# Order of work in an attention group: self scores first, context units projected in pairs

**Profile.** How to read it: one execution, slowest core, us unless ns; L and a number is a source line. 1 busy time by engine, 2 the same in 40 slices (tenths; PEclk the granted TensorE clock), 3 DMA queues, 4 the chain that set the end, 5 groups by cost and what they waited for, 6 DMA issues and landing times. The chain is left out here.

```text
span 393.0 us, 6962 instructions; the slowest of 8 cores (389.9 to 393.0 us)
## 1 busy us (share of the span) xinstructions
PE 367.0 (93%) x2608; PEld 341.1 (87%) x2608; DVE 276.9 (70%) x607; ACT 249.0 (63%) x450; POOL 228.6 (58%) x220
## 2 busy tenths in 40 slices
PE   7989999999977897899999999999999999988894
PEld 7889998988876896799899999999999999977763
DVE  3658759697878999589578579569569566563654
ACT  3655453644319547877877777778978978575031
POOL 2757576585823856576576586486585556642130
PEclk9999999999999998999999999999999999999998
DMA  7942836310014006007007006010510310010000
GB/s 214 272 161 86 230 122 163 107 30 25 2 33 142 1 2 213 2 1 268 1 16 254 0 11 258 3 50 5 213 54 5 133 49 8 2 39 16 0 2 13
DMA packets 6944, 31.47 MB, mean 80 GB/s; under 512 B 1280, under 2 KB 1536, under 8 KB 4736
## 3 DMA queue, kind: packets, MB, share of 16 engines
q1 hardware_dynamic: 6912, 31.04, 24.7%
HBM read 30.90 MB, written 0.13 MB: 79 GB/s over the span
## 5 line engine op out<-in xcount | busy, mean ns | idle before, releaser
L147 PE MATMUL b_slot<-wb_hi,ctx_features_hi 128*128 128x256 f32 (+1 forms) x200 | 59.7, 298 | 1.0 <-PEq L179 1.0
L148 PE MATMUL b_slot<-wb_lo,ctx_features_hi 128*128 128x256 f32 (+1 forms) x200 | 56.3, 282 | 0.0
L149 PE MATMUL b_slot<-wb_hi,ctx_features_lo 128*128 128x256 f32 (+1 forms) x200 | 56.0, 280 | 0.0
L843 POOL TENSOR_TENSOR wb_lo<-wb_raw,wb_hi 128x512 fp32r<-128x512 f32 (+1 forms) x16 | 39.0, 2434 | 13.1 <-DVE q_lo L1428 7.8
L1440 DVE TENSOR_REDUCE mxp<-b_slot 128x1 f32<-128x800 f32 (+1 forms) x32 | 30.9, 985 | 14.0 <-PE b_slot L149 14.0
L1222 ACT ACTIVATE probs_cross<-b_slot,mxx 128x800 f32<-128x800 f32 (+1 forms) x32 | 29.5, 926 | 14.3 <-DVE mxx L1444 13.9
L147 PEld LDWEIGHTS b_slot<-wb_hi,ctx_features_hi 128*128 128x128 f32 (+1 forms) x200 | 36.8, 184 | 1.7 <-issue 1.2
L148 PEld LDWEIGHTS b_slot<-wb_lo,ctx_features_hi 128*128 128x128 f32 (+1 forms) x200 | 36.8, 184 | 0.7
L149 PEld LDWEIGHTS b_slot<-wb_hi,ctx_features_lo 128*128 128x128 f32 (+1 forms) x200 | 36.9, 185 | 0.0
L1046 POOL TENSOR_TENSOR rx<-ssq,neg_half 128x5 f32<-128x5 f32 (+2 forms) x16 | 22.0, 1374 | 23.5 <-DVE ssq L1350 23.0
L1137 ACT ACTIVATE kx_sq<-b_slot 128x512 f32<-128x512 f32 (+1 forms) x31 | 16.0, 516 | 29.1 <-PE b_slot L149 29.0
(11 more groups left out here) (360 smaller groups left out, 1194.4 us busy)
## 6 DMA issues: line engine op xcount, KB each, us to landing
wb_raw<-dram_w_group SPq DMA_DIRECT2D x8, 1024.0 KB, 9.5
wp_raw<-dram_w_proj SPq DMA_DIRECT2D x8, 512.0 KB, 4.5
key_rows<-dram_abc_vg SPq DMA_DIRECT2D x3, 1024.0 KB, 7.9
sqk_raw<-dram_abc_sqk SPq DMA_DIRECT2D x3, 768.0 KB, 5.6
wo_raw<-dram_abc_wo SPq DMA_DIRECT2D x4, 512.0 KB, 4.6
ff_raw<-dram_w_gate SPq DMA_DIRECT2D x2, 1024.0 KB, 7.5
ff_raw<-dram_w_up SPq DMA_DIRECT2D x2, 1024.0 KB, 6.9
ff_raw<-dram_w_down SPq DMA_DIRECT2D x2, 1024.0 KB, 7.1
```

Source lines behind the costliest of these rows:

```text
L147: pe.matmul(out, lh, rh, start=first, stop=False, **kw)
L148: pe.matmul(out, lh, rl, start=False, stop=False, **kw)
L149: return pe.matmul(out, ll, rh, start=False, stop=last, **kw)
L843: pool.tensor_tensor(wb["w"][1][:, :, heads], wb["raw"][g % 2][:, :, heads], wb["w"][0][:, :, heads].bitcast(F32), ALU.subtract).then_inc( ...
```

**Starting point.**

| what | value |
|---|---|
| median of 3 runs (lowest to highest) | 396.08 us (394.72 to 396.13) |
| profiled execution, its own time | 395.01 us |
| its span, slowest core (all cores) | 393.0 us (389.9 to 393.0) |
| granted TensorE clock of the cores | 0.991 to 0.999 |
| TensorE busy | 367.0 us, 93% |
| VectorE / ScalarE / GpSimd busy | 276.9 / 249.0 / 228.6 us |

**Task.**

```python
        def _div_clamp_fp8(x, scale):
            y = jnp.clip(x.astype(jnp.float32) / scale, -FP8_MAX, FP8_MAX)
            y = y.astype(jnp.bfloat16).astype(jnp.float32)
            return _fp8_roundtrip(y)
        def _fp8_linear_pertensor(x, wq, w_scale, in_scale):
            xq = _div_clamp_fp8(x, in_scale)
            return jnp.einsum('bsi,oi->bso', xq * in_scale, wq) * w_scale
...
        def _gqa(q, k, v):
            scale = 1.0 / np.sqrt(q.shape[-1])
            scores = jnp.einsum('bsghd,btgd->bghst', q, k) * scale
            p = jax.nn.softmax(scores, axis=-1)
            return jnp.einsum('bghst,btgd->bsghd', p, v)
        b, s, _ = hidden_states.shape
        sc = cond.shape[1]
        d = qln_w.shape[0]
        nh = wq.shape[0] // d
        g = wk.shape[0] // d
        hpg = nh // g
        ln_out = _ln(hidden_states, ln_w, ln_b)
        q = _fp8_linear_pertensor(ln_out, wq, wq_scale, q_in_scale).reshape(b, s, g, hpg, d)
        q = _ln(q, qln_w, qln_b)
        k = _fp8_linear_pertensor(ln_out, wk, wk_scale, k_in_scale).reshape(b, s, g, d)
        k = _ln(k, kln_w, kln_b)
        v = _fp8_linear_pertensor(ln_out, wv, wv_scale, v_in_scale).reshape(b, s, g, d)
        core = _gqa(q, k, v).reshape(b, s, nh * d)
        qx = _fp8_linear_pertensor(ln_out, wqx, wqx_scale, qx_in_scale).reshape(b, s, g, hpg, d)
        qx = _ln(qx, qxln_w, qxln_b)
        kvx = jnp.einsum('bsi,oi->bso', cond, w_kv_x)
        kx, vx = jnp.split(kvx, 2, axis=-1)
        kx = _ln(kx.reshape(b, sc, g, d), kxln_w, kxln_b)
        vx = vx.reshape(b, sc, g, d)
        xout = _gqa(qx, kx, vx).reshape(b, s, nh * d)
        cat = jnp.concatenate([core, xout], axis=-1)
        catq = _div_clamp_fp8(cat, proj_smooth)
        return jnp.einsum('bsi,oi->bso', catq, wproj) * (proj_in_scale * proj_w_scale)
...
    x = _layernorm(x + _L0_attn_ref(x, ...), axis=-1)
    x = _layernorm(x + _L0_xattn_ref(x, ctx_2048, ...), axis=-1)
    x = _layernorm(x + _L0_ffn_ref(x, ...), axis=-1)
    return x
```

**Modification.** Three orders are rearranged, the same operations stay. On TensorE the self scores of a group go ahead of its first cross scores; X 1 goes ahead of T 0, so that T 0 and T 1 stand together; and X 3 goes ahead of the first value product, directly behind X 2. ScalarE's list follows (X 1, T 0, T 1, output weights, X 2, X 3, and only then the clipping of a feed-forward weight), and so does the list that gives out the PSUM places: X 1 and T 0 change places.

```diff
--- before.py
+++ after.py
@@ -935,9 +935,9 @@
             if g == FF_SUMMED:
                 small("TOT")
             order.append((("OX", g), 3))
-            big("T", g, 0)
             if project:
                 big("X", f, 1)
+            big("T", g, 0)
             big("T", g, 1)
             if project:
                 big("X", f, 2), small("X", f, 3)
@@ -1320,14 +1320,14 @@
                 inputs_copied(f)
                 x_drained(f, 0)
                 sums_copied(g)
+                x_drained(f, 1)
                 probs_copied(g, 0)
+                probs_copied(g, 1)
                 output_weights(g)
-                x_drained(f, 1)
-                probs_copied(g, 1)
+                x_drained(f, 2)
+                x_drained(f, 3)
                 if FF_FIRST_ROUND <= g < FF_FIRST_ROUND + FF_WEIGHTS - 1:
                     ternary_clipped(g - FF_FIRST_ROUND)
-                x_drained(f, 2)
-                x_drained(f, 3)
                 if f + 1 < GROUPS:
                     high_group(act, wb, f + 1, "ctx")
                 x_turned(f, 0)
@@ -1808,8 +1808,8 @@
                 if g == 1:
                     probs_turned(0, 2)
                     probs_turned(0, 3)
+                self_scores(g)
                 scores(g, 0, 0)
-                self_scores(g)
                 scores(g, 0, 1)
                 cross_values(g - 1, 2)
                 scores(g, 1, 0)
@@ -1825,16 +1825,16 @@
                 x_projected(f, 0)
                 projected(g - 1)
                 sums_spread(g)
+                x_projected(f, 1)
                 probs_turned(g, 0)
-                x_projected(f, 1)
                 if g == FF_SUMMED:
                     sl.wait_free(pe, "TOT")
                     pe.wait_ge(s["ff_abs"], 3)
                     sl.filled(pe.matmul(at("TOT")[:, 0, 0:3], const["ones"][:], wsum[:, 0:3], start=True, stop=True), "TOT")
                 probs_turned(g, 1)
                 x_projected(f, 2)
+                x_projected(f, 3)
                 cross_values(g, 0)
-                x_projected(f, 3)
                 x_turned(f, 0)
                 qk_turned(f)
                 cross_values(g, 1)
```

**After the run.** The kernel now needs 3.1% more time.

The changed kernel takes 408.28 us (median; 406.67 the lowest) beside 395.40 us before. The ratio is 1.0312, 95% interval 1.028 to 1.0345, by which it is slower by 11.1 to 13.6 us, about 12.3. In some executions of these kernels, the one before included, several cores run at a lowered granted clock for a long stretch (one of the four here: 422.70 us, four cores at 0.92); the medians count such executions, ratios, intervals and distances from before leave them out, and a core without that stretch is called undisturbed. The forecast was 404.6 us with a range to 407.5: the direction was right, the size too small.

A forecast was written before the change was run, and what follows sets the result against it. TensorE, 93% busy, was taken to bound the kernel in the groups; 6.0 + 0.6 + 0.6 + 2.0 = 9.2 us, less 0.7, gave +8.5 us, so 404.6 us, range 401.0 to 407.5.

The forecast's parts named there:

- The main cause: At the group boundary: self scores wait for ScalarE's copy of T 3, 6.0 us over six groups, 0.6 in group 1.
- The wait for the place of X 1: In six groups: X 2 waits for X 1's drain by ScalarE, about 0.1 us each, 0.6 us.
- The clipping: In two groups: clipping directly ahead of kx_hi pushes it about 1.4 us; estimated loss 1.0 us each, 2.0 in all.
- The credit for fewer switches: In the groups: fewer switches between fp32 and fp32r products save some tenths a group, 0.7 us in all.

**Why the prediction was right in its direction and too small in its size.**

**The main cause, and it was foreseen.** The self scores write into a PSUM place that the last turned probabilities (T 3) of the group before leave only when ScalarE has copied them, and ScalarE does that after draining the second half of the turned keys. Put ahead of the first cross scores, the self scores come before that copy. TensorE takes its matmuls in program order and stood 1.0 us in each of six groups and 0.8 in group 1: 6.8 us in seven waits on the slowest core, none before. Moving this one line alone made the kernel before 6.7 us slower (ratio 1.017, 1.012 to 1.0219). Copying T 3 ahead of the turned keys, with the rest of the change left in, took the wait from 6.8 to 0.8 us and the time from 12.3 to 4.3 us over before; the 8.0 us are the six waits, about 1.1 us each, and the clock's fall, told below, which went with them. The Trainium skill says in "PSUM — Partial Sum Buffer", section "Engine vs sequencer instructions", that matmuls start and complete in program order and that ScalarE's queue is strictly first in, first out. The trace agrees: TensorE was idle for 1.00 us up to 225.00 while the cross scores stood behind.

**Its size was read a little low.** The prediction had a wait of 1.0 us in each of six groups and of 0.6 in group 1, 6.6 in all. The groups without clipping grew from 29.6 to 30.7 us, 1.1 each, and group 1's wait brought about 1.0 (from the start of its T 2 to the next product 3.14 us instead of 2.13). That makes 7.6 us, 1.0 more.

**The wait for the place of X 1, 0.6 us in six groups, did not come.** The third unit of projected context rows (X 2) follows the second (X 1) in its PSUM place, and the prediction let it wait 0.1 us in each group for ScalarE's drain. The trace of the changed kernel has no idle time of TensorE there. With T 3 copied early and the clipping in ScalarE's idle time ahead of X 1 the groups take 29.7 instead of 29.6 us, 0.1 each, without any wait; where this comes from is open. It is contained in the 1.1 us a group above.

**The clipping: right size, half the reason.** The prediction put 1.0 us on each of the two groups that clip a feed-forward weight, because the clipping now stands between the drain of X 3 and the turned keys. The two groups did lose 1.0 us each. But putting the clipping back in front of the drains of X 2 and X 3 only halved that, to 0.5 us (the kernel was then 8.7 us over before, the clock's fall gone as well). The other half is that the new order has moved ScalarE's idle time: 2.18 us of it now lie ahead of the drain of X 1 and only 0.43 ahead of X 2's, where the kernel before had 1.40 in a group without clipping. With the clipping in the 2.18 us the loss of these groups was gone, and the kernel was 8.3 us over before instead of 12.3.

**The step that failed: the sum held waits alone, and the clock was left out.** On all eight cores of the changed kernel TensorE ran for a part of group 5 or 6 at 1.2 instead of 2.4 GHz (granted clock 0.83 and 0.82 in two stretches of 5 us on core 5), and a score product took 0.54 instead of 0.34 us; that group was 1.6 us longer than its twin. Ahead of the drop TensorE had waited twice within 2.6 us, 0.82 us with the turning of the keys, because their normalising came late, and 1.01 us for T 3. With either of the two waits taken away no core had such a drop after 200 us: none of 8 with T 3 copied early, none of 8 with the cross scores first, none of 8 with the clipping moved into ScalarE's idle 2.18 us, and none of 8 with T 3 early and the clipping there. Cutting the first wait to 0.28 us was also enough, on the four cores that this can be read from. So the drop after 200 us needs both waits close together: that is shown. They do not bring it every time: the same pair stood at both clipping groups of each core, and one of the two brought it, 8 falls in 16 pairs; why is not settled. A smaller pair in group 1, 0.90 and 0.77 us, brought the same fall on one core of the changed kernel, and on 5 of 48 over the six kernels that have it. Traffic of the DMA engines was not the cause, as the fall came at a DMA share of 0.00 and stayed away at 0.95. The Trainium skill, "TensorE: Matmul & The Clock Gate", section "HAM oscillation — how this bites in real kernels", tells of a kernel whose bursts of matmuls wait for DMA between them and find the clock down to 1.2 GHz afterwards. The trace agrees in the outcome, with 0.82 to 0.83 granted after the two waits; but there the waits are of several microseconds, and here they were 0.82 and 1.01 us, for other engines.

**The credit for fewer switches, 0.7 us, was wrong.** Three changes to and fro between fp32 and fp32r products are gone in each group, and with ScalarE's works in time nothing is won: 29.7 us a group beside 29.6 before. In the trace of before the change from self to cross scores has no price either. The last of four self-scores products starts 0.03 us ahead of the next cross-scores product, and that one 0.37 us ahead of its follower; the 0.40 us together are what one of each takes without a change, 0.22 and 0.18 us.

The sum as it came out on core 5: 7.6 for the longer groups, nearly all of it T 3's place, 2.0 for the clipping, 1.6 for the clock, 0.1 for the rest, 11.3 us, beside 11.1 to 13.6 measured on the device. The prediction's 8.5 lacks the clock (1.6), the under-read wait (1.0) and the wrong credit (0.7), and has 0.6 for the place of X 1 where 0.1 is left for all the rest.

**What to carry to other kernels.**

Before moving work on the bounding engine to the front, look up who held its PSUM place last and when the draining engine, in its own order, gives that back; a matmul that seems free to go can wait for a copy two places down another engine's list. When units are paired on one engine, the idle time of the engine that drains them moves too, and what used to fill the old gap has to move into the new one. Price two waits that fall close together higher than their sum, since the clock may fall after them, as it did here.

**What the runs showed of the hardware.**

The clock's answer to waits was steep here. After 200 us, a single wait of 1.0 us in each group left it at 1.00 on 8 of 8 cores. The same wait with 0.82 us ahead of it brought 1.2 GHz in 8 of 16 pairs, once on each of 8 cores, for a loss of 1.6 us; with 0.28 us ahead of it, in none of 8 pairs on four cores. Waits of 0.90 and 0.77 us in group 1 brought it on 5 of 48 cores. Changes of form between plain fp32 and fp32r products cost nothing that the groups' lengths show.
